# Thirty of 32 column tiles split for the adjacency product, with raw and parts rings of five halves each

### What is the reference?

```python
# x: (4096, 128), adj: (4096, 4096)
h = proj(mobius_matvec(weight, layernorm(x)))
h = proj(mobius_add(h, hyp_bias))
x_tangent = logmap0(h)
support_t = adj @ x_tangent            # 4096 x 4096 by 4096 x 128
h = proj(expmap0(support_t))
x = x + proj(expmap0(relu(logmap0(h))))

f = relu(layernorm(x) @ Wi.T + bi)     # 128 -> 256
for l in range(2):                     # 64 groups of 64 rows, 16 experts
    f = relu(f @ Ws[l].T + f @ Wr[l, route].T + br[l, route] + f)
out = x + f @ Wo.T + bo                # 256 -> 128
```

### What does the change do?

30 of the 32 tiles of a block are split (15 halves) and two are native; `last` becomes 512 KB. The raw ring goes from 7 to 5 places, the parts ring from 4 to 5. The split of x covers 30 tiles, in eight groups of which the last has two tiles. `h0` gets a place of its own in the memory that the split buffers leave free after the row blocks, and no longer lies in the raw ring.

```diff
-PART = 4
+PART = 5
 SW = CW // SUBS
 SK = CK // SUBS
-SPLIT = CHUNKS - 1
-HALVES = SPLIT * SUBS
-RING = HALVES // 2
+HALVES = CHUNKS * SUBS - 1
+SPLIT_TILES = HALVES * SK
+SPLIT_QUADS = (SPLIT_TILES + 3) // 4
+RING = HALVES // 3
...
-        raw = sb("raw", [P, RING * SW + CW])
+        raw = sb("raw", [P, RING * SW + SW])
...
-            xt_hi = sb_split("xt_hi", [P, SPLIT * CK, D])
-            xt_lo = sb_split("xt_lo", [P, SPLIT * CK, D])
+            xt_hi = sb_split("xt_hi", [P, SPLIT_TILES, D])
+            xt_lo = sb_split("xt_lo", [P, SPLIT_TILES, D])
...
+        h0 = sb("h0", [P, KH, N])
-        h0 = raw[:, 0:KH * N].rearrange("p (k n) -> p k n", k=KH)
...
-        last = raw[:, RING * SW:RING * SW + CW]
+        last = raw[:, RING * SW:RING * SW + SW]
+
+        def halves_of(c):
+
+            return [h for h in range(c * SUBS, (c + 1) * SUBS) if h < HALVES]
...
         def unit_full(b, half):
-            return (2 * b + half // RING + 1) * 16
+            return (HALVES // RING * b + half // RING + 1) * 16
...
-            sp.dma_start(last, adj_t[0, :, SPLIT * CW:]).then_inc(last_loaded, 16)
+            sp.dma_start(last, adj_t[0, :, HALVES * SW:]).then_inc(last_loaded, 16)
...
             def split_hi(b, par, c):
-                for h in range(c * SUBS, (c + 1) * SUBS):
+                for h in halves_of(c):
...
             def split_lo(b, par, c):
-                for h in range(c * SUBS, (c + 1) * SUBS):
+                for h in halves_of(c):
...
-                        if c == SPLIT:
-                            if k == 0:
+                        if half == HALVES:
+                            if k_in == 0:
                                 pe.wait_ge(last_loaded, b * 16 + 16)
                             if first:
                                 pe.wait_ge(xt_sum, t + 1)
-                            mm = T.matmul(bank[par][:, :], xm[:, t, :], last[:, k * ROWS:(k + 1) * ROWS],
+                            mm = T.matmul(bank[par][:, :], xm[:, t, :], last[:, k_in * ROWS:(k_in + 1) * ROWS],
                                           start=False, stop=(t == KT - 1))
```

More of the change, by code:

```diff
@@ L313, in build, with quad_of @@
         unit = [raw[:, r * SW:(r + 1) * SW] for r in range(RING)]
-        last = raw[:, RING * SW:RING * SW + CW]
+        last = raw[:, RING * SW:RING * SW + SW]
+        def halves_of(c):
+            return [h for h in range(c * SUBS, (c + 1) * SUBS) if h < HALVES]
         def part_of(par, half):
             return ((1 - par) * (HALVES % PART) + half) % PART
+        def quad_of(g):
+            return slice(4 * g, min(4 * g + 4, SPLIT_TILES))
         def unit_full(b, half):
-            return (2 * b + half // RING + 1) * 16
+            return (HALVES // RING * b + half // RING + 1) * 16
         def h0_at(n):
@@ L377, in load_block @@
                     sp.wait_ge(native_used, b)
-                    sp.dma_start(last, adj_t[bass.ds(b, 1), :, SPLIT * CW:].rearrange("a p n -> (a p) n")
+                    sp.dma_start(last, adj_t[bass.ds(b, 1), :, HALVES * SW:].rearrange("a p n -> (a p) n")
                                  ).then_inc(last_loaded, 16)
@@ L526, in hi_quad @@
             def hi_quad(g):
-                act.wait_ge(xt_sum, 4 * g + 4)
-                nc.scalar.activation(xt_hi[:, 4 * g:4 * g + 4, :], xm[:, 4 * g:4 * g + 4, :], ACT.Copy).then_inc(xt_hi_made, 1)
+                act.wait_ge(xt_sum, quad_of(g).stop)
+                nc.scalar.activation(xt_hi[:, quad_of(g), :], xm[:, quad_of(g), :], ACT.Copy).then_inc(xt_hi_made, 1)
             def support(b, par):
@@ L567, in block_step @@
                     scale_quad(1)
-                    for g in range(SPLIT):
+                    for g in range(SPLIT_QUADS):
                         if g + 2 < QUADS:
@@ L573, in block_step @@
                 for c in range(CHUNKS):
-                    if c < SPLIT:
-                        split_hi(b, par, c)
+                    split_hi(b, par, c)
                     if c == ACT_SUPPORT_AT:
@@ L903, in lo_quad @@
             def lo_quad(g):
-                quad = slice(4 * g, 4 * g + 4)
+                quad = quad_of(g)
                 dve.wait_ge(xt_hi_made, g + 1)
@@ L969, in block_step @@
                     sum_quad(0)
-                    for g in range(SPLIT):
-                        sum_quad(g + 1)
+                    for g in range(SPLIT_QUADS):
+                        if g + 1 < QUADS:
+                            sum_quad(g + 1)
                         lo_quad(g)
@@ L980, in block_step @@
                 for c in range(CHUNKS):
-                    if c < SPLIT:
-                        split_lo(b, par, c)
+                    split_lo(b, par, c)
                     if c == DVE_NORMALISE_AT and not (isinstance(b, int) and b < 2):
```

### What does the profiler show before the change?

One profiled execution on the slowest core, in us unless ns is written; L12 is line 12 of the kernel. 1 busy time (PEld: TensorE's weight loads), 2 busy tenths in 40 slices (PEclk: granted clock), 3 DMA queues, 4 the chain that ended last, 5 costly groups with the idle time before them and its releaser, 6 DMA issues.

```text
span 352.9 us, 6878 instructions
## 1 busy us (share of the span) xinstructions
PE 318.9 (90%) x1737; PEld 254.6 (72%) x1737; DVE 269.7 (76%) x696; ACT 228.5 (65%) x559; POOL 89.8 (25%) x130
## 2 busy tenths in 40 slices
PE   2830797999999999999999999999979999999996
PEld 2820443478688687786886886874479999999995
DVE  2598866738989888989888888886667677777771
ACT  1792563479596795895976958913756666666663
POOL 4000000002432212032031022311263455555520
PEclk9985799999999999999999999999999999999999
DMA  6999999999999999999999999933001111111111
GB/s 200 337 382 416 432 414 395 342 335 337 367 339 333 415 385 376 391 324 402 391 331 406 369 367 406 334 101 131 0 5 32 27 32 30 30 30 30 30 30 30
DMA packets 33124, 88.77 MB, mean 252 GB/s; under 512 B 14544, under 2 KB 15056, under 8 KB 31440
## 3 DMA queue, kind: packets, MB, share of 16 engines
q1 hardware_dynamic: 31984, 84.87, 64.9%
q0 software_dynamic: 1120, 3.67, 3.0%
HBM read 84.33 MB, written 4.19 MB: 251 GB/s over the span
## 4 chain that ended last, share of the span: by engine, by line
PE 74%; DVE 8%; DMA 7%; issue 3%; ACT 2%; POOL 2%; SPq 1%; POOLq 0%; DVEq 0%; ACTq 0%
PE banks L1165 11%; PE banks L1167 11%; PE banks L1166 11%; PE banks L1227 10%; PE banks L1235 10%; PE banks L1144 8%; PE banks L1247 5%; PE banks L1153 4%; DMA raw<-adj_t 4%; DMA xm<-x 3%; DVE sc L648 1%; POOL ga L442 1%; ACT adj_hi L524 1%; DVE adj_lo L891 1%; PE banks L1114 1%
## 5 line engine op out<-in xcount | busy, mean ns | idle before, releaser
L891 DVE TENSOR_TENSOR adj_lo<-raw,adj_hi 128x1024 fp32r<-128x1024 f32 x98 | 116.7, 1228 | 22.1 <-ACT adj_hi L524 20.0
L524 ACT ACTIVATE adj_hi<-raw 128x1024 fp32r<-128x1024 f32 x98 | 102.5, 1065 | 36.7 <-DMA raw<-adj_t 23.3
L1165 PE MATMUL banks<-adj_hi,xt_hi 128*128 128x512 f32 x196 | 80.6, 411 | 0.4 <-DVE adj_lo L891 0.4
L621 ACT ACTIVATE work<-banks,f_w 128x128 f32<-128x128 f32 x160 | 54.4, 366 | 36.5 <-PE banks L1235 29.8
L1167 PE MATMUL banks<-adj_hi,xt_lo 128*128 128x512 f32 x196 | 76.6, 391 | 0.0
L1166 PE MATMUL banks<-adj_lo,xt_hi 128*128 128x512 f32 x196 | 76.4, 390 | 0.0
L1001 DVE TENSOR_TENSOR f_w<-weff,ws 128x1028 f32<-128x1028 f32 x40 | 49.2, 1234 | 22.5 <-ACT work L621 21.2
L474 POOL COPY f_h<-raw 128x128 f32 x80 | 45.4, 596 | 40.6 <-PE banks L1227 36.0
L1227 PE MATMUL banks<-f_h,f_w 128*128 128x128 f32 x320 | 42.5, 276 | 1.8 <-issue 1.4
L1165 PEld LDWEIGHTS banks<-adj_hi,xt_hi 128*128 128x128 f32 x196 | 36.9, 188 | 9.4 <-issue 1.9
L1166 PEld LDWEIGHTS banks<-adj_lo,xt_hi 128*128 128x128 f32 x196 | 36.9, 188 | 8.7 <-issue 1.7
(11 more groups left out here) (197 smaller groups left out, 338.8 us busy)
## 6 DMA issues: line engine op xcount, KB each, us to landing
raw<-adj_t SPq DMA_DIRECT2D x112, 512.0 KB, 8.1
weff<-wr_t SPq DMA_DIRECT2D x4, 2056.0 KB, 25.7
raw<-adj_t SPq DMA_DIRECT2D x8, 1024.0 KB, 8.7
out_t<-rl SPq DMA_DIRECT2D x80, 32.0 KB, 1.5
xm<-x SPq DMA_DIRECT2D x4, 512.0 KB, 9.2
xt_in<-x_t SPq DMA_DIRECT2D x4, 512.0 KB, 9.6
xr<-x POOLq DMA_DIRECT2D x8, 256.0 KB, 7.7
x2t_dram<-x2t_out POOLq DMA_DIRECT2D x6, 256.0 KB, 6.6
```

The lines of the kernel that those rows point to most:

```text
L524: nc.scalar.activation(adj_hi[:, part_of(par, h), :], unit[h % RING], ACT.Copy).then_inc(hi_made, 1)
L621: nc.scalar.activation(dst[:, k * P:(k + 1) * P], bank[first + k][:, 0:P], ACT.Relu, bias=weights[:, at:at + 1]).then_inc(made, 1)
L891: V.tensor_tensor(adj_lo[:, at, :], unit[h % RING], adj_hi[:, at, :].bitcast(F32), ALU.subtract).then_inc(lo_made, 1)
L1165: T.matmul(bank[par][:, :], xt_hi[:, t, :], hi, start=(t == 0), stop=False)
```

### How fast was the old version?

| | |
|---|---|
| time, median of 3 runs | 356.85 us (354.3 to 357.22) |
| the profiled execution: time / span | 354.34 us / 352.9 us |
| TensorE matmul busy | 318.9 us (90%) |
| VectorE busy | 269.7 us (76%) |
| ScalarE busy | 228.5 us (65%) |
| GpSimd busy | 89.8 us (25%) |
| DMA, hardware queue of the loads | 84.87 MB, 64.9% of 16 engines' span |
| DMA, software queue | 3.67 MB, 3.0% |
| chain that ended last, by engine | PE 74%, DVE 8%, DMA 7%, issue 3% |

### What was predicted before the run?

TensorE sets the pace, but the prediction expected the shorter ring's supply to eat its gain: 356.85 - 0.9 (block 0) + 7 x 0 (later blocks) = 356.0 us, between 350.8 and 363.0 us.

### What happened to the run time?

Slower: a run takes 5.3% more time than it did.

The changed kernel takes 375.57 us (median of 4 runs, 372.67 to 377.64) against 357.04 us; the ratio is 1.0529, 95% interval 1.0452 to 1.0606. It is 5.3% slower, and the profiled execution's span goes from 352.9 to 371.2 us.

A forecast was written before the change was run, and what follows sets the result against it.

The forecast's parts named there:

- TensorE alone would need 23.52 us per block: Later row blocks: two more split tiles save 0.36 us per block, 2.5 us in seven blocks, leaving TensorE 23.52 us each.
- the case that the supply follows: Rival for the whole kernel: the DMA engines keep up, all of the 2.5 us and 0.9 us are kept, 353.4 us.
- 0.9 us for block 0: Block 0: with 1.5 MB less asked for ahead of the first reload, TensorE's pause shrinks by about 1 us; 0.9 counted.
- the shorter ring: Raw ring of halves: with five places, fewer bytes are in flight while 1.5% more per microsecond is wanted, eating the gain.
- 7 x 0: Sum's term for seven row blocks: no change each, the period staying near 23.9 us.
- a ring turn of five places: Raw ring in row blocks: five places with a half every 1.57 us turn in 7.8 us, less than the 8.1 us landing.
- the wanted pace: Later row blocks: a half every 1.57 us, with TensorE alone needing 23.52 us per block.
- the strongest way to slower: Rival: the shorter ring starves the split during VectorE's row work, about 1 us per block, 363 us; slower by over 1%: 0.31.
- DMA busy share of 0.99 at 368 GB/s: Row blocks before the change: DMA engines already that busy, given as a reason to doubt that the supply follows.
- VectorE's room: Row blocks: one more 1.23 us subtraction on 21.15 busy us makes 22.4 of 23.52, little room for chained short operations.

### Why was the prediction wrong?

The kernel became 5.3% slower (375.57 us), where next to no change (356.0 us) was forecast. The main cause is that the change set two new limits of nearly the same height, and in the later blocks each of them is enough. The first is the raw ring of five: halves are asked for only five ahead, and the loads then cannot feed the split fast enough. On an otherwise equal kernel with 30 tiles split, and with VectorE's row work moved behind the fifteenth half, asking five instead of seven ahead took the time from 352.20 to 367.77 us and a block from 23.56 to 25.71 us; on the kernel before, with 28 tiles split, it took 357 to 368.54 us and 23.88 to 25.40 us. The second is the order of VectorE's work: the fifteenth half's subtraction stands behind row work of about 2.7 us. With 30 tiles split, seven places and this order the kernel took 365.11 us (25.40 us a block); with that one piece of row work moved behind the fifteenth half it took 352.20 us. The two do not add: either one alone holds a block at 25.4 to 26.0 us, and only with both gone does TensorE set the pace. In the changed kernel itself it is the second whose wait shows: between 120 and 235 us TensorE waited 8.7 us for low parts, 8.5 of them for the fifteenth half. With that row work moved and five places kept, the one wait gave way to more and shorter ones, most of them for other halves, and a block took 25.96 us. Of the 18.3 us that the profiled span grew by, 10.5 lie in blocks 2 to 7, and 7.1 in blocks 0 and 1.

Point by point:

- That TensorE alone would need 23.52 us per block with 30 tiles split was right: with both limits gone a block took 23.56 us, and TensorE was busy 23.61 of the 23.61 us of one block. The whole kernel then took 352.20 us, where 353.4 us had been given for the case that the supply follows. That the sum came so near is in part luck: it counted 0.9 us for block 0, which in that run ended at 72.2 us, where it had ended at 72.0 us.
- That the shorter ring is the danger was right; the step that failed is its size, the change of the period that the forecast put at nothing (23.9 us a block, "7 x 0"). The prediction saw that a ring turn of five places (7.8 us at the wanted pace) is shorter than the landing time of 8.1 us, but let the pace settle at 23.9 us, as if the landing time would shrink as needed. It did shrink, and that was not enough. In the kernel with five places and the row work moved, where the ring alone is left, a half landed after 5.5 us. At the wanted pace that leaves 2.3 us of a turn, just what rounding and subtracting take (1.07 and 1.23 us) without any waiting for their turn on two engines that also do row work. The pace fell until there was room for the waiting: at 25.96 us per block a half is due every 1.73 us, a turn of five is 8.7 us, and 3.2 us are left. This split of the turn is an estimate from a median. The case named as the strongest way to slower, a ring that starves the split during VectorE's row work, put the loss at 1 us per block. The ring alone cost 1.5 us per block on the kernel before and 2.1 to 2.4 us with 30 tiles split and the row work moved; in the changed kernel blocks 2 to 7 took 1.75 us longer each.
- The prediction took the DMA busy share of 0.99 at 368 GB/s for a sign that the DMA engines were near their limit. At the rate that was wanted, about 374 GB/s (368 times 23.88/23.52), they were not: with seven places and the row work moved, they moved 376 GB/s at a share of 1.00, and with five places 353 GB/s at a share of 0.97.
- VectorE's room was judged by its sum, 22.4 of 23.52 us, and the sum was right: 22.01 of 23.61 us with both limits gone. What the sum hid was the order, the second limit, which has no term in the prediction. Before the change the native stretch of 3.43 us followed the fourteenth half, and VectorE's row work ran beside it without TensorE needing a low part. After it there is a fifteenth half to subtract behind the row work, and TensorE reached it 1.49 us too early in block 4.
- Block 0 was to end 0.9 us earlier, since the first reloaded half would land sooner. It did land sooner, 9.13 instead of 13.01 us after it was asked for, but with five places it is the sixth half instead of the eighth, and TensorE reached it at 51.2 instead of 53.2 us. So TensorE's pause there shrank only from 2.39 to 2.00 us, and the block ended 1.4 us later, with a granted clock of 0.64 instead of 0.75 between 30 and 50 us; why the clock differed is open.
- Block 1, which the prediction did not treat apart, took 29.3 instead of 23.6 us. It is the first block to be split, and ScalarE waited 7.2 us there for halves to land, where it had waited 2.8 us. TensorE paused 1.93 us for the fifteenth half, behind the row work; then the granted clock fell to 0.50, the lower of its two levels (1.2 GHz), and the native stretch took 3.41 us instead of 1.72. The pause alone does not explain that: with seven places and the same order TensorE paused 1.95 us at the same place, and the clock stayed at 1.00. The kernels that ask five ahead with 30 tiles split differ in this block: 27.6 us between native starts in the changed kernel, 24.5 us with the row work moved, and 27.5 us with the row work moved, a raw ring of seven and a parts ring of four. Why is open.

The Trainium skill, in "DMA: Bandwidth & Descriptors", section "Anatomy of one DMA — SWDGE (gpsimd) path", puts a transfer issued from GpSimd at about 2.0 us fixed plus its bytes at 436 GB/s; for 512 KB that is, as an estimate, 3.2 us. The loads here are issued from SyncE, and their median with five places was 5.1 us with several standing in line; no run here shows one alone.

### What carries over to other kernels?

Size a ring by its turn: places times the interval at which one is due must cover the landing time under load and the time that a place is held, waiting in line on the splitting engines included. Here, as an estimate from median landing times, seven places left 4.3 us beside a landing of 6.7 us and fed TensorE, and five left 2.3 us beside 5.5 us at the wanted pace and did not. If the turn does not cover both, the landing time may shrink, as it did here, but count on the pace falling too. When a native or otherwise self-sufficient stretch is shortened, look at what in-order side work it covered, and place that work behind the last step that TensorE still waits for. Two limits of the same height hide each other: undoing either one left a later block at 25.4 us or more here, and the 6 to 10 us that it gave back lay mostly ahead of block 3; undoing both gave back 23 us and a block of 23.56 us.

### What did the runs show of the hardware that was not expected?

The busy share of the DMA engines was 0.97 at 353 GB/s and 1.00 at 376 GB/s in later blocks of kernels that load the same halves, and 1.02 at 430 GB/s between 30 and 50 us of the kernel before, with other loads among them. So a share near 1 did not mean that no more could be moved; it showed that loads were under way nearly all the time.
